# Second layer of a two-layer model: each expert's adapter picked before use, four batches in the pipeline, the turned context read back from memory

**Trace summary.** How to read it: one execution, slowest core, us unless ns; L and a number is a source line. 1 busy time by engine, 2 the same in 40 slices (tenths; PEclk the granted TensorE clock), 3 DMA queues, 4 the chain that set the end, 5 groups by cost and what they waited for, 6 DMA issues and landing times. The chain is left out here.

```text
span 1121.8 us, 22420 instructions
## 1 busy us (share of the span) xinstructions
PE 991.0 (88%) x6827; PEld 752.0 (67%) x6827; DVE 588.7 (52%) x1614; ACT 462.1 (41%) x1453; POOL 273.0 (24%) x311
## 2 busy tenths in 40 slices
PE   3799899999899868699999999955899999999997
PEld 2577777777777753254666899953667767767765
DVE  2266666666666666777311233322556556556453
ACT  1476776667767653001001122211344444444442
POOL 6112111111111112000550000002443543543532
PEclk9899999999999998799999999985999999999999
DMA  6664455445564309730010477772011011011000
GB/s 177 147 139 109 127 135 132 116 103 130 128 137 91 90 12 406 219 81 1 23 38 0 158 264 264 269 240 54 27 39 38 28 38 40 26 38 40 26 18 9
DMA packets 94949, 116.56 MB, mean 104 GB/s; under 512 B 34191, under 2 KB 73640, under 8 KB 94796
## 3 DMA queue, kind: packets, MB, share of 16 engines
q1 hardware_dynamic: 91020, 110.72, 34.8%
q0 software_dynamic: 3072, 5.06, 2.0%
q10 hardware_dynamic: 816, 0.26, 0.1%
HBM read 85.09 MB, written 33.22 MB: 105 GB/s over the span
## 5 line engine op out<-in xcount | busy, mean ns | idle before, releaser
L440 DVE TENSOR_REDUCE neg_max<-psum 112x1 f32<-112x375 f32 x256 | 138.9, 543 | 110.1 <-PE psum L544 108.7
L364 ACT ACTIVATE probs<-psum,neg_max 112x375 f32<-112x375 f32 x256 | 148.2, 579 | 105.7 <-DVE neg_max L440 103.9
L551 PE MATMUL psum<-ident,probs 112*125 112x112 f32 x768 | 129.5, 278 | 13.4 <-ACT probsT L371 11.3
L551 PEld LDWEIGHTS psum<-ident,probs 112*125 112x125 f32 x768 | 115.7, 189 | 28.7 <-ACT probs L364 14.3
L544 PE MATMUL psum<-k_pack,q_pack 128*112 128x376 f32 x256 | 115.7, 453 | 4.1 <-DMA q_pack<-q_parts_dram 4.1
L299 POOL TENSOR_TENSOR v_sb<-v_sb,bv_rows 125x256 f32<-125x256 f32 x48 | 35.0, 730 | 204.4 <-ACT v_sb L356 204.4
L446 DVE COPY probsT<-psum 125x336 f32<-125x336 f32 x160 | 79.7, 498 | 4.7 <-PE psum L551 4.6
L857 ACT ACTIVATE gated<-psum_b 128x448 f32<-128x448 f32 x32 | 17.4, 543 | 147.7 <-PE psum_b L1178 147.6
L1533 ACT ACTIVATE diff<-diff 112x256 f32<-112x256 f32 x128 | 52.2, 408 | 59.5 <-DVE diff L1690 57.1
L1475 POOL TENSOR_TENSOR x_less<-x3n,bd_rows 112x2048 f32<-112x2048 f32 x16 | 72.3, 4517 | 9.7 <-DVE x3n L1682 9.7
L1878 PE MATMUL psum_c<-wd,hT 128*112 128x512 f32 x128 | 65.5, 615 | 1.2 <-ACT hT L1524 1.2
(11 more groups left out here) (283 smaller groups left out, 1982.7 us busy)
## 6 DMA issues: line engine op xcount, KB each, us to landing
k_pack<-k_parts_dram SPq DMA_DIRECT2D x48, 375.0 KB, 5.7
k_parts_dram<-k_parts SPq DMA_DIRECT2D x16, 750.0 KB, 4.2
w1e<-in_L_ffn_ew SPq DMA_DIRECT2D x20, 512.0 KB, 4.0
w3e<-in_L_ffn_ew SPq DMA_DIRECT2D x20, 512.0 KB, 4.9
w2e<-in_L_ffn_ew SPq DMA_DIRECT2D x20, 512.0 KB, 5.8
ctx_sb<-in_ctx SPq DMA_DIRECT2D x16, 375.0 KB
ctx_c<-in_ctx SPq DMA_DIRECT2D x16, 375.0 KB
q_pack<-q_parts_dram SPq DMA_DIRECT2D x96, 56.0 KB, 6.1
```

What stands on the lines that cost most here:

```text
L364: act.activation(probs[:, h % 4], score_bank(h), ACT.Exp, bias=neg_max[:, p, h:h + 1], accum_out=denom[:, p, h:h + 1]).then_inc(probs_read ...
L440: dve.tensor_reduce(neg_max[:, p, h:h + 1], score_bank(h), AX, ALU.max, negate=True).then_inc(rowmax_ready, 1)
L551: ins = pe.transpose(probsT_bank(h)[:, c * T:(c + 1) * T], probs[:, h % 4, c * SK:(c + 1) * SK], ident[0:T, 0:T])
```

**Starting point.**

| | before |
|---|---|
| time, median of 3 runs (lowest to highest) | 1124.69 us (1123.81 to 1124.75) |
| profiled execution, its own time | 1123.6 us |
| its span, first to last instruction | 1121.8 us |
| mean granted TensorE clock | 0.968 |
| TensorE matmul busy in the span | 991.0 us (88%) |
| VectorE, ScalarE, GpSimd busy | 588.7, 462.1, 273.0 us |
| cross attention, about | 0 to 560 us |
| second layer, first and last instruction | 757.6 us to the end |
| matmul busy from 900 to 1000 us | 96.89 of 100 us, clock 1.00 |

**Computes.**

```python
# 16 batches, T = 112 rows of x, S = 375 rows of ctx_1024, width D = 256
x = x + L0_cross_attention(layernorm(x), ctx_1024)        # first stage
x = x + L0_routed_ffn(layernorm(x))                       # second stage, 16 experts, top 2
# third stage ("second layer"), for each batch:
enc = layernorm(x)
Sim = (enc @ w1)[:, :, None] + (ctx @ w2)[:, None, :] + einsum('bid,bjd->bij', enc * w3, ctx) + b_sim
hq_hat = softmax(Sim, axis=2) @ ctx
hc_bar = softmax(max(Sim, axis=2), axis=1) @ enc          # one row of 256 for a batch
feats = concat([enc, hq_hat, enc * hq_hat, enc * hc_bar], axis=-1)
x = x + feats @ W_qv + b_qv                               # W_qv: 1024 x 256
n = layernorm(x)
base = n @ W_base + b_base
for e in range(8):
    h = relu(n @ Wd1[e] + bd1[e])                         # 64 hidden columns
    losses[e] = mean((h @ Wd2[e] + bd2[e] - n) ** 2)      # one number for a batch
idx = argmin(losses)
out = x + base + relu(n @ Wa_down[idx] + ba_down[idx]) @ Wa_up[idx] + ba_up[idx]
```

**Change tried.**

- In the first stage each turned context (256 x 375) is also stored to device memory, on the queue that stores the parts of K; the copy that refills the buffer two batches later waits for the store. The second layer loads the turned context from there, and its own six transposes and two copies per batch are gone.
- Of the adapter only the chosen expert is computed: VectorE turns the least loss into an index, GpSimd reads it into a register and copies that expert's 256x64 and 65x256 matrices (the last row holds both output biases) into fixed tiles, and TensorE uses those.
- The reconstruction uses 64-row tiles: for each expert one matmul of 64 rows by 256 columns, the two of a pair on the two halves of the rows and into two banks. The zeroed tile and the 128x2048 clearing of it by GpSimd in the second stage are gone.
- The part of the mixing that has enc times the pooled row is folded into the weights (mix_w = W0 + pooled * W3, made by VectorE), so six row blocks of W_qv are multiplied instead of eight.
- The bodies of the second layer are written out for all batches in place of a hardware loop, the gathers of the expert rows run four batches ahead, the reconstruction of a batch is split over two bodies, and the order of the steps on every engine is new. The copy of the turned probabilities moved from VectorE to ScalarE.

```diff
+                wait(sp, prep_copied, PREP * b + CTX1 + 1)
+                sp.dma_start(ctxT_dram[bass.ds(b, 1)].rearrange("o (k r) s -> r (o k) s", r=P), ctxT[:, p]).then_inc(ctxT_stored[p], 16)
...
+                    wait(act, ctxT_stored[p], 8 * (b - p))
...
-            layer2.clear(pool)
...
-        self.wd2 = sb("wd2", [P, ET, 2 * D]); self.bd2_rows = sb("bd2_rows", [T, E, D])
-        self.wa_down = sb("wa_down", [P, KD, E, R]); self.ba_down = sb("ba_down_sb", [P, ET])
-        self.wa_up = sb("wa_up", [P, ET, D]); self.ba_up = sb("ba_up_sb", [E, D])
...
+        self.wd2 = sb("wd2", [P, ET, D]); self.bd2_rows = sb("bd2_rows", [T, E, D])
+        self.wa_down = sb("wa_down", [P, KD, E, R]); self.ba_down = sb("ba_down_sb", [R, E])
+        self.wa_up = sb("wa_up", [R + 1, E, D])
...
+        def in_turn(body):
+            for b in range(-1, B + 1):
+                body(b)
...
+                wait(sp, s["sim_filled"], b - 1)
+                sp.dma_start(ctxT[:, p], ctxT_dram[b].rearrange("(k r) s -> r k s", r=P)).then_inc(ctxT_loaded[p], 16)
...
+            def select(b):
+
+                wait(pool, s["expert_chosen"], b + 1)
+                wait(pool, s["out_filled"], b)
+                wait(pool, s["base_row_ready"], 2)
+                e = pool.value_load(expert[0:1, 0:1], min_val=0, max_val=E - 1)
+                pool.tensor_copy(down_sel[:, :, 0:R], w.wa_down[:, :, bass.ds(e, 1), :].rearrange("p k o r -> p k (o r)")).then_inc(s["down_selected"], 1)
+                pool.tensor_copy(down_bias[:], w.ba_down[:, bass.ds(e, 1)]).then_inc(s["down_selected"], 1)
+                pool.tensor_copy(up_sel[:], w.wa_up[:, bass.ds(e, 1), :].rearrange("r o d -> r (o d)")).then_inc(s["up_selected"], 1)
...
+            gather(0)
+            pool.memset(eps_row[:], EPS).then_inc(const_step, 1)
+            gather(1)
+            pool.memset(ones[:], 1.0).then_inc(const_ready, 1)
+            pool.wait_ge(const_step, 1)
+            power_enc(0)
+            gather(2)
+            power_enc(1)
+            pool.iota(order[:], pattern=[[-1, E]], base=E, channel_multiplier=0, allow_small_or_imprecise_dtypes=True).then_inc(const_ready, 1)
+            pool.memset(down_sel[:, :, R:P], 0.0).then_inc(const_ready, 1)
+            pool.wait_ge(w.loaded, 16 * w.DMAS)
+
+            def body(b):
+                if is_batch(b):
+                    power_x3(b)
+                if is_batch(b + 1):
+                    add_bias(b + 1)
+                if is_batch(b):
+                    less_bias(b)
+                if is_batch(b - 1):
+                    select(b - 1)
+                if is_batch(b + 3):
+                    power_enc(b + 3)
+                if is_batch(b + 4):
+                    gather(b + 4)
+            in_turn(body)
...
+                act.activation(aT[0:R, :], psum[0:R, SIM_BANK, Z], ACT.Relu, bias=down_bias[:]).then_inc(s["a_ready"], 1)
...
+            copy_encT(0)
+            act.wait_ge(w.loaded, 16 * w.DMAS)
+
+            def body(b):
+                if is_batch(b - 1):
+                    square(b - 1, 2)
+                if is_batch(b):
+                    copy_x3T(b)
+                if is_batch(b + 1):
+                    exp_scores(b + 1)
+                if is_batch(b - 1):
+                    square(b - 1, 3)
+                if is_batch(b + 1):
+                    copy_probsT(b + 1)
+                if is_batch(b):
+                    relu_h(b)
+                if is_batch(b + 1):
+                    exp_tops(b + 1)
+                    copy_attended(b + 1)
+                if is_batch(b):
+                    square(b, 0)
+                if is_batch(b - 1):
                     relu_a(b - 1)
+                if is_batch(b + 2):
+                    if is_batch(b):
+                        wait(act, s["diff_ready"], ET * b + 2)
+                    copy_encT(b + 2)
+                if is_batch(b):
+                    square(b, 1)
+            in_turn(body)
...
                 for k in range(KD):
-                    ins = dve.tensor_scalar(feats[:, 3 * KD + k], feats[:, k], pooled[:, k:k + 1], None, ALU.mult)
-                ins.then_inc(s["feats_ready"], 1)
+                    ins = dve.scalar_tensor_tensor(out=mix_w[:, k], in0=w.wqv[:, 3 * KD + k], scalar=pooled[:, k:k + 1], in1=w.wqv[:, k],
+                                                   op0=ALU.mult, op1=ALU.add)
+                ins.then_inc(s["mix_w_ready"], 1)
...
+                losses = psum[0:1, ROW_BANK, LOSS]
...
+                dve.tensor_reduce(least[:], losses, AX, ALU.min).then_inc(s["choice_step"], 1)
+                wait(dve, s["choice_step"], 3 * b + 1)
+                dve.scalar_tensor_tensor(out=hits[:], in0=losses, scalar=least[:], in1=order[:], op0=ALU.is_equal, op1=ALU.mult).then_inc(s["choice_step"], 1)
+                wait(dve, s["choice_step"], 3 * b + 2)
...
+                wait(dve, s["choice_step"], 3 * b + 3)
+                wait(dve, s["down_selected"], 2 * b)
+                dve.tensor_scalar(expert[:], top_hit[:], -1.0, float(E), ALU.mult, ALU.add).then_inc(s["expert_chosen"], 1)
...
+            def body(b):
+                if is_batch(b):
+                    add_x3(b)
+                if is_batch(b - 1):
+                    differ(b - 1, 2)
+                    differ(b - 1, 3)
+                if is_batch(b):
+                    norm_x3(b)
+                if is_batch(b + 1):
+                    top_scores(b + 1)
+                if is_batch(b + 3):
+                    add_experts(b + 3)
+                if is_batch(b + 1):
+                    norm_probs(b + 1)
+                    top_of_tops(b + 1)
+                if is_batch(b + 3):
+                    stats_enc(b + 3)
+                if is_batch(b - 1):
                     choose(b - 1)
+                if is_batch(b + 1):
                     copy_top(b + 1)
+                if is_batch(b + 2):
+                    norm_enc(b + 2)
+                if is_batch(b):
+                    differ(b, 0)
+                    differ(b, 1)
+                if is_batch(b + 1):
                     pooled_feats(b + 1)
                     product_feats(b + 1)
+                if is_batch(b - 1):
+                    add_out(b - 1)
+                if is_batch(b + 2):
+                    weigh_enc(b + 2)
+            in_turn(body)
...
+            def mix(b):
+                wait(pe, s["hq_copied"], b + 1)
+                wait(pe, s["x3T_copied"], b)
+                wait(pe, s["expert_chosen"], b - 1)
+                for k in range(KD):
+                    pe.matmul(psum[0:T, ROW_BANK, 0:D], feats[:, k], w.wqv[:, KD + k], start=k == 0, stop=False)
+                wait(pe, s["mix_w_ready"], b + 1)
+                for k in range(KD):
+                    pe.matmul(psum[0:T, ROW_BANK, 0:D], encT[:, b % 2, k], mix_w[:, k], start=False, stop=False)
+                wait(pe, s["product_ready"], b + 1)
+                for k in range(KD):
+                    ins = pe.matmul(psum[0:T, ROW_BANK, 0:D], feats[:, KD + k], w.wqv[:, 2 * KD + k], start=False, stop=k == KD - 1)
+                ins.then_inc(s["hcq_filled"], 1)
...
+                wait(pe, s["down_selected"], 2 * (b + 1))
...
+                wait(pe, s["probs_ready"], min(b + 3, B))
+                wait(pe, s["row_top_ready"], min(b + 3, B))
+                for k in range(KD):
+                    ins = pe.matmul(psum[:, SIM_BANK, Z], down_sel[:, k], x3T[:, b % 2, k], start=k == 0, stop=k == KD - 1)
+                ins.then_inc(s["z_filled"], 1)
...
-                pe.matmul(psum[0:T, REC_BANK + t % 2, :], hT[:, t], w.wd2[:, t], start=True, stop=True).then_inc(s["rec_filled"], 1)
+                if t == 1:
+                    wait(pe, s["encT_copied"], min(b + 2, B))
+                if t == 3:
+                    wait(pe, s["encT_copied"], min(b + 3, B))
+                for a in range(2):
+                    half = slice(a * R, (a + 1) * R)
+                    ins = pe.matmul(psum[0:T, REC_BANKS[t % 2] + a, 0:D], hT[half, t], w.wd2[half, t], start=True, stop=True)
+                ins.then_inc(s["rec_filled"], 1)
...
+                wait(pe, s["up_selected"], b + 1)
+                pe.matmul(psum[0:T, AT_BANK, 0:D], aT[:], up_sel[:], start=False, stop=True).then_inc(s["out_filled"], 1)
...
+            def body(b):
+                if is_batch(b - 1):
+                    reconstruct(b - 1, 2)
+                    reconstruct(b - 1, 3)
+                if is_batch(b + 1):
                     scores(b + 1)
+                if is_batch(b):
+                    x3_transposed(b)
+                    hidden(b)
+                if is_batch(b + 1):
                     tops_transposed(b + 1)
                     probs_transposed(b + 1)
+                if is_batch(b - 1):
+                    sum_losses(b - 1)
+                if is_batch(b + 1):
                     top_to_rows(b + 1)
+                    attended(b + 1)
+                if is_batch(b):
```

(129 more changed lines are left out.)

335 lines of the change are left out of this document (73 added, 262 removed).

**Forecast.** TensorE was taken to bound the second layer (matmuls busy 19.38 of 20 us). From 1124.7 us, minus 84 for the batches, minus 6 for start and drain, plus 2 for the store, came 1037 us, range 1018 to 1062.

**Effect.** Run time went up by 0.84%.

The kernel after takes 1133.4 us (median of 4 runs, 1132.28 to 1134.57) against 1124.37 us before (4 runs): ratio 1.0084, 95% interval 1.0072 to 1.0097. It is slower by 0.8%, or 9.0 us, where 87 us less were forecast.

The account below looks back on a forecast made before the run.

Parts of the forecast that it names:

- 5.4 us of matmuls per batch: Second layer, TensorE: context transposes 0.96, wa_down 1.58, wa_up with bias product 1.42 + about 0.47, mixing 0.98 us leave.
- up to 2.0 more: Second layer, reconstruction on TensorE: loses up to half, 2.0 us more, if its two 64-row halves run side by side.
- 13.3 to 15.3 us: Second layer: the range to which TensorE's work per batch was to fall.
- the term of 15.2 us per batch: Second layer: a batch was to take 15.2 us, 5.6 less than 20.78, fifteen times, for 84 us.
- the two paths that I took to be short of cover: Second layer: mixing through x3's norm to TensorE, and losses through GpSimd's copies to the adapter, have less work to hide behind.
- the start and the drain of the layer: Second layer's two ends: gathers issued earlier and fewer products were to give perhaps 6 us more.
- the store of the turned context: First stage: one added transfer per batch was to cost 0 to 5 us, taken as 2.
- the rival that I had named, at about 1190 us: Stores delay K's transfer into TensorE's path by 4 us and more, 16 times; step order holds batches at 21 us; slower: 0.03.

**Why the prediction was wrong.**

**The main cause.** The new order put VectorE's additions of the experts' rows into x_all, and the scaling of the probabilities behind them, beside GpSimd's 4.5 us subtraction (x_less), and while it runs VectorE's additions do not get through. TensorE waits for the scaled probabilities, stands still for about 2.9 us in nearly every batch, and after that runs for some 6 us mostly at the lower clock. With that subtraction written as eight smaller instructions, and nothing else changed, the kernel took 1040.88 us in place of 1133.4. That is 92.5 of the 96 us between the forecast of 1037 and the measurement; that the rest is so small is in part luck, as the smaller terms below show.

**What of it was right.** I had named TensorE as the bound (19.38 of 20 us busy), counted 5.4 us of matmuls per batch as leaving it, and up to 2.0 more if the two 64-row halves of the reconstruction ran side by side. They do: at full clock a batch's reconstruction takes two groups of eight 64-row matmuls of 1.12 us each, where it took eight 512-column matmuls at 1.02 us for two before. I had expected 15.2 us for a batch, the rest being lost to waits. With the subtraction in pieces a batch takes 14.96 us, and 14.92 with most of the subtraction left out.

The working behind it was looser than that agreement. I had put TensorE's work at 13.3 to 15.3 us: that is about the length of a batch, 20.78, less 7.4 and 5.4, where the work before was 20.16 us, and it adds up the lengths of records that overlap. In the run with the pieces TensorE is busy for 14.13 us, so 6.0 us left it; the records add up to 5.4 and 4.1 - 2.2 = 1.9 for the reconstruction, 7.3 together. The two inaccuracies nearly cancel.

**The step that failed** was the term of 15.2 us per batch. It came from adding up TensorE's work and the two paths that I took to be short of cover: from the mixing through the norm of x3, and from the losses through GpSimd's copies to the adapter. Neither set the batch. The path that did runs from the scores to the scaled probabilities (probs_n), on VectorE. I took VectorE's instructions at the lengths they had in the kernel before, where the same additions ran 7.5 us after the subtraction had ended (480 ns each); and I looked at the order of each engine's steps for what waits on a semaphore, not for what runs at the same time on the other side. In the kernel after, the pair starts 0.55 us into the subtraction and takes 4.76 us in place of 0.96. TensorE stands still for 2.93 us until probs_n is there. The additions' place alone is not the whole cause: with them behind the scaling, the scaling was held (3.15 us in place of 0.41) and the kernel took 1099.8 us. With the scaling moved to ScalarE besides, it took 1049.86 us though the 4.5 us subtraction stayed whole.

The measured interval between batches is (1109.29 - 793.86) / 15 = 21.03 us by the starts of the subtraction, against 20.64 before. Over 15 intervals the term was off by 15 x (21.03 - 15.2) = 87 us.

**The clock nearly doubles the price.** I had reckoned with full clock, as before. After the 2.93 us standstill the records show 6.15 us at a clock of 0.53, the 1.2 GHz level almost throughout: twelve matmuls of the attended context take 2.90 us there in place of 1.56. The same work, from the transposes of the probabilities to the pooling, takes 6.15 us there and 3.70 us (914.66 to 918.36) with the subtraction in pieces, so 2.4 us per batch is the clock and 2.9 the wait, together about the 5.5 us by which 20.50 exceeds 14.96. That the clock is a consequence and not a cause of its own is shown by the run with seven eighths of the subtraction left out: TensorE's list of instructions is the same, the clock 1.00. The price of a fall is not fixed: with the additions behind the scaling, where TensorE waited 1.8 us, five of 15 batches had the lower level, and each took 4.2 to 6.2 us more than the others.

The Trainium skill ("SBUF — State Buffer", section "SBUF: two separate sides") describes a pair of SBUF ports that VectorE and GpSimd share as an exclusive lock, taken for a whole instruction by whichever starts first, and counts VectorE's instructions with two SBUF inputs (against a GpSimd instruction that reads SBUF) and those in a two-port mode among those that need it. The runs agree in what was held and for how long: the two additions, each with two SBUF inputs, took 4.76 us beside the whole subtraction and 1.35 us beside the pieces of 0.75 us. Beside the whole subtraction ScalarE's scaling (0.59 us) and VectorE's maximum from PSUM, where the matmuls put their results (0.26 us), were not held. The scaling on VectorE has one SBUF input and was held all the same, while the statistics that VectorE takes over one SBUF tensor of 112x256 were not held beside the pieces (0.40 us); in which mode each of them ran no run shows. That a lock on ports is what holds them is likewise the account of the Trainium skill; the runs show which instructions were held, and until when.

**The smaller terms.** For the start and the drain of the layer I had put 6 us of gain. The layer does begin 2.8 us earlier (754.77 us in place of 757.57), though in four runs that differ from the kernel after in the second layer alone it begins between 754.66 and 758.69, so that the 2.8 is within the scatter. Its first subtraction starts 39.1 us later in place of 33.8, and from the last subtraction to the end it is 23.4 us in place of 20.8: 5.1 us lost in all. It is not the long subtraction that ate this gain: with the subtraction in pieces the same two stretches are 38.7 and 21.5 us, 5.6 us more than before, where I had put 6 less. There this miss was in part covered by others: the 15 intervals gave 87 us where I had put 84, and the stages ahead of the layer took 2.9 us less than before where I had put 2 more. So 1040.88 lies near 1037 partly by luck. The start is read from the trace and was not tried by itself. The timeline of the kernel after, at the start of the layer:
```profile
770.40 2.28 DVE L1702 TENSOR_TENSOR wa_up<-wa_up,bbase_row 1x2048 f32<-1x2048 f32 x1
770.50 2.62 POOL L1435 TENSOR_TENSOR enc_rstd<-enc_var,minus_half 112x1 f32<-112x1 f32 x1
...
773.19 0.19 POOL L1472 MEMSET down_sel<- 128x128 f32 x1
...
773.49 2.19 PE L1757 MATMUL psum_c<-ctxT_c,enc_w 128*112 128x375 f32 x3 [6.03 <-POOL down_sel L1472]
```
Here it is the other way round: VectorE adds a bias row to one partition for 2.28 us, and GpSimd's 112x1 power, 0.55 to 0.58 us elsewhere, takes 2.62 beside it and ends 0.44 us behind it. The scores wait for the clearing that stands behind it on GpSimd.

For the store of the turned context I had put 2 us, with 0 to 5 as bounds. The profile shows TensorE's wait for q_pack go from 4.1 to 5.1 us in all, and the second stage's last scatter at 577.64 us in place of 580.34, but in the other four runs with these same stages the wait is 0.6 to 5.0 us and the last scatter at 577.00 to 580.98 us. Neither difference stands out from that scatter, so what the store costs, and what the removal of GpSimd's clearing gives back, was not measured. Of the rival that I had named, at about 1190 us, the half with the stores in the way of K did not come about; the other half, a batch held at 21 us, did (21.03 us), but I had put it down to the order of steps without saying what in it, and had given slower only 0.03.

The sum of the measured terms: -2.8 + 5.3 + 15 x 0.39 + 2.6 = 10.9 us, the difference of the two spans.

**What to carry to other kernels.**

When steps are reordered across engines, lay VectorE's and GpSimd's instructions side by side in time: a long GpSimd instruction on SBUF can hold VectorE's instructions on SBUF tensors until it ends (here the additions and the scaling, not the statistics or a reciprocal of one column), and shows up as their length, not as idle time. A group whose mean time grew at the same shape (480 to 2009 ns here) is the sign. Either split the long instruction (8 pieces were worth 92.5 us here, though they take a third longer), or let beside it only what reads PSUM or runs on ScalarE; and where TensorE then waits two to three microseconds per round, reckon with the clock too: it was 2.4 us a batch on top of 2.9 us of waiting here.

**What the runs showed of the hardware that was not expected.**

- A wait of 1.8 us was followed by full clock in ten of fifteen intervals and by the lower level in the other five, in one and the same execution: 16.9 to 17.4 against 21.2 to 23.2 us for the same instructions. There the fall costs more than the wait.
- An instruction can be held past more than one piece. In the run with eight pieces the normalisation of enc (one SBUF tensor in, 112x256) began at 916.36 and took 1.67 us in place of 0.41; it ended 0.15 us behind the last piece (917.88). Its mean there is 1.15 us, while the two additions together took 1.35 us in place of 0.96. Most pieces are not longer beside VectorE (median 727 ns, against 725 in the run that kept only one), but the longest took 943.
- Two matmuls on the two 64-row halves of the array, into two banks, cost about as much as one: 16 of 64 rows by 256 columns take 2 x 1.12 us; the eight of 128 rows by 512 columns that did the same work before take about 4.1 (1.02 us for two). The Trainium skill ("TensorEngine Tiling (Array Packing)", section "Theoretical Speedup") gives up to 2x for a contraction of 64 or fewer; the trace agrees with 1.8.
